# Graph attention over 6144 nodes on one core: adjacency in 12 KB rows, interleaved row blocks, and two of four probability tiles turned by the DMA crossbar

**Trace summary.** One profiled execution on the slowest core, in us unless ns is written; L12 is line 12 of the kernel. 1 busy time (PEld: TensorE's weight loads), 2 busy tenths in 40 slices (PEclk: granted clock), 3 DMA queues, 4 the chain that ended last, 5 costly groups with the idle time before them and its releaser, 6 DMA issues.

```text
span 1003.1 us, 20075 instructions
## 1 busy us (share of the span) xinstructions
PE 974.8 (97%) x7083; PEld 730.4 (73%) x7083; DVE 872.4 (87%) x1667; ACT 621.9 (62%) x1112; POOL 405.6 (40%) x798
## 2 busy tenths in 40 slices
PE   5869999999999999999999999999999999999998
PEld 3337777777777777777777777777777777777777
DVE  4999988988889989889888898898988889988874
ACT  4455666666666666666666666666666666666675
POOL 1143434435434434344354254442443543534233
PEclk9999999999999999999999999999999999999999
DMA  8577889788888898988888988898888988888833
GB/s 264 148 187 205 213 213 212 203 212 209 211 196 227 210 203 220 217 194 213 208 216 216 202 213 206 210 218 207 208 203 216 218 193 218 212 208 217 201 65 69
DMA packets 219605, 202.72 MB, mean 202 GB/s; under 512 B 157936, under 2 KB 182640, under 8 KB 219504
## 3 DMA queue, kind: packets, MB, share of 16 engines
q1 hardware_dynamic: 219504, 201.43, 81.9%
HBM read 160.50 MB, written 3.15 MB: 163 GB/s over the span
## 4 chain that ended last, share of the span: by engine, by line
PE 93%; DVE 4%; issue 1%; SPq 1%; DMA 1%; ACT 0%; DVEq 0%; ACTq 0%
PE ps_pt L422 18%; PE ps_out L445 12%; PE ps_out L447 12%; PE ps_out L446 12%; PE ps_scores L406 12%; PE ps_scores L408 12%; PE ps_scores L407 12%; DVE probs L671 2%; DVE adj_in L660 1%; DMA v_stage<-v 1%; PE ps_out L392 1%; SPq L246 1%; PE ps_out L460 1%; DVE v_lo L653 1%; PE ps_out L378 0%
## 5 line engine op out<-in xcount | busy, mean ns | idle before, releaser
L521 ACT CAST pt_hi<-ps_pt 128x512 f16<-128x512 f32 x432 | 252.0, 584 | 330.6 <-PE ps_pt L422 329.3
L691 DVE TENSOR_TENSOR pt_lo<-ps_pt,pt_hi 128x512 f16<-128x512 f32 x432 | 295.4, 685 | 104.1 <-ACT pt_hi L521 100.2
L671 DVE CUSTOM_DVE_ANT_0 probs<-ps_scores,adj_in,s_unscale 128x1024 f32<-128x1024 f32 x288 | 367.4, 1276 | 2.7 <-PE ps_scores L408 0.6
L529 ACT ACTIVATE probs<-probs,exp_bias 128x1024 f32<-128x1024 f32 x288 | 331.6, 1151 | 20.6 <-DVE exp_bias L685 20.6
L350 POOL CAST planes<-probs 128x256 f16<-128x256 f32 x288 | 107.1, 400 | 489.3 <-issue 474.8
L422 PEld LDWEIGHTS ps_pt<-ident,probs 128*128 128x128 f32 x1728 | 215.0, 141 | 82.9 <-DVE pt_lo L691 3.4
L422 PE MATMUL ps_pt<-ident,probs 128*128 128x128 f32 x1728 | 259.4, 273 | 2.2 <-DVE pt_lo L691 2.2
L447 PE MATMUL ps_out<-pt_lo,v_hi 128*128 128x256 f16 x864 | 235.5, 273 | 0.0
L446 PE MATMUL ps_out<-pt_hi,v_lo 128*128 128x256 f16 x864 | 235.5, 273 | 0.0
L445 PE MATMUL ps_out<-pt_hi,v_hi 128*128 128x256 f16 x864 | 235.5, 273 | 0.0
L406 PE MATMUL ps_scores<-ut_hi,h_hi 128*128 128x512 f16 x576 | 218.7, 380 | 15.5 <-DVE unit_max L671 10.6
(11 more groups left out here) (67 smaller groups left out, 620.6 us busy)
## 6 DMA issues: line engine op xcount, KB each, us to landing
adj_in<-adj SPq DMA_DIRECT2D x288, 512.0 KB, 4.4
x_ln<-x SPq DMA_DIRECT2D x24, 128.0 KB, 4.6
v_stage<-v SPq DMA_DIRECT2D x6, 512.0 KB, 7.2
x_res<-x SPq DMA_DIRECT2D x24, 128.0 KB, 3.1
y<-out_sb SPq DMA_DIRECT2D x24, 128.0 KB, 3.1
planes_t<-planes SPq DMA_TRANSPOSE x144, 4.9
w_sb<-w SPq DMA_DIRECT2D x1, 64.0 KB, 1.9
```

Of the source, the lines that this page charges most:

```text
L521: nc.scalar.copy(pt_hi[:, t % PT_RING], ps_pt[:, t % 2]).then_inc(pt_hi_done, 1)
L529: nc.scalar.activation(piece, piece, ACT.Exp, bias=exp_bias[:, b:b + 1], scale=1.0, accum_out=unit_sum[:, b, u:u + 1]).then_inc(exp_done[b ...
L671: nc.vector.tensor_tensor_reduce(out=probs[:, slot[j, b, u], :], in0=ps_scores[:, n % 2, :], in1=adj_in[:, n % ADJ_RING, :].bitcast(F32), ...
L691: nc.vector.tensor_tensor(pt_lo[:, t % PT_RING], ps_pt[:, t % 2], pt_hi[:, t % PT_RING], ALU.subtract).then_inc(pt_lo_done, 1)
```

**Starting point.**

| | us |
|---|---|
| time, median of 3 | 1004.62 (1004.36 to 1004.64) |
| profiled execution | 1004.92 |
| its span | 1003.1 |
| TensorE (PE) busy | 974.8 (97%) |
| VectorE (DVE) busy | 872.4 (87%) |
| ScalarE (ACT) busy | 621.9 (62%) |
| GpSimd (POOL) busy | 405.6 (40%) |
| main DMA queue, share of 16 engines' span | 81.9% |

**Task.**

```python
h = relu(layernorm(x))                        # x: (6144, 128) float32
anchor_adj = einsum('md,de,ne->mn', h, weight, input)   # input: (6144, 128), weight: (128, 128)
scores = where(adj > 0, anchor_adj, -2**32 + 1)         # adj: (6144, 6144) int32
out = x + softmax(scores / 0.07, axis=1) @ input
```

**Modification.** Row blocks are formed otherwise: block b of a group of 1024 rows has every eighth row, beginning with row b, so that eight blocks of x are one load with eight neighbouring rows (4 KB) on each partition. That load serves layer norm and the residual, where before each pair loaded x twice (`x_ln`, `x_res`). A pair's result leaves as two neighbouring rows (1 KB) per partition. The adjacency is loaded three units at a time (128 rows of 12 KB, 1.5 MB) through a ring of four such loads; the rows of one load lie eight rows apart in memory. Of the four tiles of every unit TensorE now turns two and the crossbar two, each in a DMA transpose of its own, with a ring of six plane buffers. The steps at which GpSimd splits, SyncE issues and TensorE multiplies those tiles move: the time from issuing a DMA transpose to the step that multiplies its tile goes from 7 steps to 10, and the copy-out comes four steps later. The staging buffers of the setup (`vt`, `v_stage`) move into slots of `probs` that are not used yet, with waits for them, and the splitting of v begins one step earlier and goes every second step, not every third.

```diff
@@ -26,13 +26,19 @@
 H_LIFT = 2.0 ** 8
 EXPONENT_BITS = 0x7F800000
-ADJ_RING = 6
+ADJ_RING = 4
+ADJ_UNITS = 3
 PT_RING = 4
-PLANE_RING = 3
+PLANE_RING = 6
+X_RING = 3
+X_BLOCKS = 8
+DMA_TILES = (2, 2)
 PROB_SLOTS = 16
 def gnn_attention(nc, x, adj, inp, weight, out):
@@ -51,27 +57,29 @@
     HALF = STEPS // 2
     CH_TILE = TILE // P
     PER_UNIT = UNIT // TILE
-    PE_TILES = 3
+    X_PAIRS = X_BLOCKS // 2
     EXP_A = HALF + 2
     EXP_B = STEPS
-    SPLIT = STEPS + 1
-    SEND = STEPS + 3
+    SPLIT = STEPS - 1
+    SEND = SPLIT + 2
     TURN = STEPS + 4
     PV_PE = TURN + 3
-    PV_DMA = STEPS + 10
-    COPY = PV_DMA + PER_UNIT * (UNITS - 1) + 2
+    PV_DMA = STEPS + 11
+    COPY = PV_DMA + PER_UNIT * UNITS + 1
     TURN_OUT = COPY + 2
     FINISH = TURN_OUT + 2
-    Q_TURN = 14
-    Q_SCALE = 15
+    Q_TURN = 17
+    Q_SCALE = 18
     END = STEPS * PAIRS + FINISH + 1
-    SPLIT_V = HALF + 3
+    SPLIT_V = HALF + 2
+    VT_SLOT = 4
+    V_SLOT = 10
     SCALE_STEPS = 7
     RSTD_STEPS = 6
     assert D == P and PAIRS >= 4 and N % UNIT == 0 and N // TILE == STEPS
     assert FINISH - 2 * STEPS <= Q_TURN < Q_SCALE < STEPS
-    assert (PV_DMA - PV_PE) % PER_UNIT == PE_TILES
+    assert (PV_DMA - PV_PE) % PER_UNIT == 0 and RB % X_BLOCKS == 0 and UNITS % ADJ_UNITS == 0
     def at(G, first, every, count):
...
@@ -80,13 +88,19 @@
             if odd == 0 and 0 <= k < count:
                 yield j, k
-    order = []
-    for j in range(PAIRS):
-        for u in range(UNITS):
-            for a in range(PER_UNIT):
-                order.append((STEPS * j + PER_UNIT * u + (PV_PE + a if a < PE_TILES else PV_DMA), j, u, a))
-    order.sort()
+    def crosses(u, a):
+        return a >= PER_UNIT - DMA_TILES[u % 2]
+    tiles = [(j, u, a) for j in range(PAIRS) for u in range(UNITS) for a in range(PER_UNIT)]
+    pe_tiles = [k for k in tiles if not crosses(*k[1:])]
+    dma_tiles = [k for k in tiles if crosses(*k[1:])]
+    pe_tile = {k: t for t, k in enumerate(pe_tiles)}
+    dma_tile = {k: d for d, k in enumerate(dma_tiles)}
+    order = sorted((STEPS * j + (PV_DMA if crosses(u, a) else PV_PE) + PER_UNIT * u + a, j, u, a)
+                   for j, u, a in tiles)
     place = {(j, u, a): p for p, (_, j, u, a) in enumerate(order)}
...
@@ -113,15 +127,13 @@
         def sem(name):
             return ctx.enter_context(nc.semaphore(name))
-        v_stage = sb("v_stage", [P, N], F32)
         v_hi = sb("v_hi", [P, N], F16)
         v_lo = sb("v_lo", [P, N], F16)
-        vt = sb("vt", [P, N], F32)
         ut_hi = sb("ut_hi", [P, N], F16)
         ut_lo = sb("ut_lo", [P, N], F16)
         probs = sb("probs", [P, PROB_SLOTS, UNIT], F32)
-        adj_in = sb("adj_in", [P, ADJ_RING, UNIT], I32)
+        adj_in = sb("adj_in", [P, ADJ_RING, ADJ_UNITS, UNIT], I32)
         planes = sb("planes", [P, PLANE_RING, 2, CH_TILE, 2, P], F16)
         planes_t = sb("planes_t", [P, PLANE_RING, 2, CH_TILE, 2 * P], F16)
         pt_hi = sb("pt_hi", [P, PT_RING, CH_TILE, 2, P], F16)
...
@@ -214,15 +224,20 @@
         block = ctx.enter_context(nc.Block())
-        def rows(j):
-            return slice(j * 2 * P, (j + 1) * 2 * P)
-        def block_rows(j, b):
-            return slice((2 * j + b) * P, (2 * j + b + 1) * P)
-        def pe_tile(j, u, a):
-            return (j * UNITS + u) * PE_TILES + a
+        vt = probs[:, VT_SLOT:VT_SLOT + UNITS, :].rearrange("p u n -> p (u n)")
+        v_stage = probs[:, V_SLOT:V_SLOT + UNITS, :].rearrange("p u n -> p (u n)")
+        def blocks_of(rows):
+            return rows.rearrange("(t p b) n -> t b p n", p=P, b=X_BLOCKS)
+        def pairs_of(rows):
+            return rows.rearrange("(t p q b) d -> t q p b d", p=P, q=X_PAIRS, b=2)
+        def x_pair(j):
+            b = 2 * (j % X_PAIRS)
+            return x_in[:, j // X_PAIRS % X_RING, b:b + 2, :]
         def ps_vt(h):
             return ps_pt[:, h % 2].rearrange("p c b m -> p (c b m)")
@@ -236,10 +251,11 @@
...
@@ -247,49 +263,48 @@
                              inp.rearrange("(c p) d -> p c d", p=P)[:, u * cu:(u + 1) * cu, :]
                              ).then_inc(v_loaded[u], 16)
-            def load_adj(n):
-                j, b, u = n // (2 * UNITS), n % (2 * UNITS) // UNITS, n % UNITS
-                s = n % ADJ_RING
-                if n >= ADJ_RING:
-                    sp.wait_ge(masked_done, n - ADJ_RING + 1)
-                sp.dma_start(adj_in[:, s, :], adj[block_rows(j, b), u * UNIT:(u + 1) * UNIT]
+            def load_adj(k):
+                block, first = k * ADJ_UNITS // UNITS, k * ADJ_UNITS % UNITS * UNIT
+                s = k % ADJ_RING
+                if k >= ADJ_RING:
+                    sp.wait_ge(masked_done, ADJ_UNITS * (k - ADJ_RING + 1))
+                sp.dma_start(adj_in[:, s].rearrange("p t n -> p (t n)"),
+                             blocks_of(adj)[block // X_BLOCKS, block % X_BLOCKS, :, first:first + ADJ_UNITS * UNIT]
                              ).then_inc(adj_loaded[s], 16)
-            def turn_planes(j, u):
-                n = UNITS * j + u
-                s = n % PLANE_RING
-                sp.wait_ge(plane_lo_done, n + 1)
-                if n >= PLANE_RING:
-                    sp.wait_ge(pv_done, place[(n - PLANE_RING) // UNITS, (n - PLANE_RING) % UNITS, PE_TILES] + 1)
+            def turn_planes(j, u, a):
+                d = dma_tile[j, u, a]
+                s = d % PLANE_RING
+                sp.wait_ge(plane_lo_done, d + 1)
+                if d >= PLANE_RING:
+                    sp.wait_ge(pv_done, place[dma_tiles[d - PLANE_RING]] + 1)
                 sp.dma_start_transpose(planes_t[:, s].rearrange("p h c (b m) -> p (h c b) m", m=P),
                                        planes[:, s].rearrange("p h c b k -> p (h c b k)")
                                        ).then_inc(planes_turned[s], 16)
             def store_out(j):
                 sp.wait_ge(out_ready, j + 1)
-                sp.dma_start(out[rows(j), :].rearrange("(b p) d -> p b d", p=P), out_sb[:]).then_inc(out_stored, 16)
-            def load_x_res(j):
-                if j >= 1:
-                    sp.wait_ge(out_ready, j)
-                sp.dma_start(x_res[:], x[rows(j), :].rearrange("(b p) d -> p b d", p=P)).then_inc(x_res_loaded, 16)
-            load_x_ln(0)
+                sp.dma_start(pairs_of(out)[j // X_PAIRS, j % X_PAIRS], out_sb[:]).then_inc(out_stored, 16)
+            load_x(0)
             sp.dma_start(w_sb[:], weight).then_inc(w_loaded, 16)
             for u in range(UNITS):
                 load_v(u)
-            for n in range(ADJ_RING):
-                load_adj(n)
+            for k in range(ADJ_RING):
+                load_adj(k)
             for G in range(END):
                 j, g = divmod(G, STEPS)
-                if G % 2 == 0 and ADJ_RING <= G // 2 + ADJ_RING - 1 < 2 * UNITS * PAIRS:
-                    load_adj(G // 2 + ADJ_RING - 1)
-                for jj, u in at(G, SEND, PER_UNIT, UNITS):
-                    turn_planes(jj, u)
-                if g == 0 and j + 1 < PAIRS:
-                    load_x_ln(j + 1)
-                for jj, _ in at(G, FINISH - STEPS, 1, 1):
-                    load_x_res(jj)
+                k, odd = divmod(G - 1, 2 * ADJ_UNITS)
+                if odd == 0 and ADJ_RING <= k + ADJ_RING - 1 < 2 * UNITS // ADJ_UNITS * PAIRS:
+                    load_adj(k + ADJ_RING - 1)
+                for a in range(PER_UNIT):
+                    for jj, u in at(G, SEND + a, PER_UNIT, UNITS):
+                        if crosses(u, a):
+                            turn_planes(jj, u, a)
+                t, odd = divmod(j + 3, X_PAIRS)
+                if g == 0 and odd == 0 and 1 <= t and X_PAIRS * t < PAIRS:
+                    load_x(t)
                 for jj, _ in at(G, FINISH + 1, 1, 1):
                     store_out(jj)
...
@@ -338,19 +353,19 @@
                 nc.gpsimd.tensor_tensor(h_lo[:, j % 2, :], h_full[:], h_hi[:, j % 2, :], ALU.subtract
                                         ).then_inc(h_lo_done, 1)
-            def split_planes(j, u):
-                n = UNITS * j + u
-                s = n % PLANE_RING
+            def split_planes(j, u, a):
+                d, n = dma_tile[j, u, a], UNITS * j + u
+                s = d % PLANE_RING
                 pool.wait_ge(exp_done[0], n + 1)
                 pool.wait_ge(exp_done[1], n + 1)
-                if n >= PLANE_RING:
-                    pool.wait_ge(planes_turned[s], 16 * (n // PLANE_RING))
-                for b in range(2):
-                    p = probs[:, slot[j, b, u], PE_TILES * TILE:].rearrange("p (c k) -> p c k", c=CH_TILE)
+                if d >= PLANE_RING:
+                    pool.wait_ge(planes_turned[s], 16 * (d // PLANE_RING))
+                for b in range(2):
+                    p = probs[:, slot[j, b, u], a * TILE:(a + 1) * TILE].rearrange("p (c k) -> p c k", c=CH_TILE)
                     nc.gpsimd.tensor_copy(planes[:, s, 0, :, b, :], p).then_inc(plane_hi_done, 1)
```

(113 more changed lines are left out.)

**Outcome.** Change in run time: -3.8%.

| | before | after |
|---|---|---|
| time, median, us | 1004.49 | 965.83 (965.5 to 966.79) |
| ratio after to before | | 0.962 (0.9603 to 0.9637) |
| span of the profiled execution, us | 1003.1 | 964.2 |
| one pair of row blocks, middle of the kernel, us | 39.56 | 37.78 |

The kernel is 38.7 us faster. (Before is the median of four executions here, of three above.) The last line of the table is the time from a pair's first score matmul to the next pair's, read from the starts of those instructions in the trace.

The account below looks back on a forecast made before the run. TensorE was taken as the bound: 1004.6 us less 60 for the tiles taken from it, plus 7 for the two ends, gave 952 us; 4 us more for late planes gave 956 us, range 942 to 1000.

Parts of the forecast that it names:

- The main cause: Whole kernel: TensorE bounds; 144 of its 432 tiles leave it at 0.42 us each, 60 us, all on the path.
- The DMA term: Per pair: 38.6 us of packet time against about 36.8 us, expected to fit closely; late planes cost 4 us more.
- its rival: DMA engines saturate at about the present mixture's cost: 42.8 us a pair, about 1045 us; chance of slower 0.16.
- The hope in longer rows: DMA loads: longer rows should take less per byte, helping the close fit; no size of its own given.
- The two ends: Drain: GpSimd's 4.3 us a unit against TensorE's 3.5, later copy-out, 6 us lost; start: larger x load, 1 us.
- GpSimd's size: Whole kernel: GpSimd gains 310 us to about 716 us; per pair about 30 us of 37, holding except in the drain.

**Why the prediction was right in its direction, and which steps missed.**

The forecast was 956 us, with a range of 942 to 1000; the kernel takes 965.83 us.

**The main cause was named rightly: TensorE bounds, and turns fewer tiles.** TensorE was busy in every microsecond of the middle of the kernel before, and the change takes 144 of its 432 groups of four transposes away. The trace has a matmul start every 0.109 us there, so a group is 0.436 us (the forecast took 0.42 from a rounded share of the chain) and all of them are 62.8 us. Two runs show that this is the gain. With one crossbar tile of four put back and all else of the change kept, the kernel took 1006.85 us and a pair of row blocks 39.56 us, as before the change. With two crossbar tiles and a scheduling stop removed (next point), it took 947.22 us and a pair 36.94 us, exactly six groups less.

**The missing term: a stop of TensorE once a pair.** The forecast had no wait of TensorE on VectorE, and this is the step that failed. TensorE turns the next pair's normalised rows (h) in the PSUM buffer from which VectorE makes the result of a finished pair. The change moves that write of the result four steps later and the transposes of h only three, so one step stays between them where there were two. TensorE, now with less to do per step, comes there before VectorE is done and starts those transposes 0.94 us after its previous matmul, not 0.11 us: 0.83 us, in 21 pairs, 17 us. Moving the transposes one step later took the time from 965.83 to 947.22 us. With one crossbar tile the same single step was enough, if barely: the write ended 0.32 us before the transposes started, and 0.15 us is how close they follow it where TensorE waits. There TensorE is slower (39.56 us a pair) and VectorE's mask operation shorter (691 against 842 ns). Which of the two matters more was not tried apart. So the change as made realises 38.7 us of gain, and a single constant holds back nearly half as much again.

**The DMA term was too large: 4 us forecast for late planes, none measured outside the drain.** The only two waits of TensorE for planes, 1.7 us together, come at 957.6 and 959.5 us, after the last score, where GpSimd had split those tiles last; they belong to the drain below. The forecast summed packet times to 38.6 us for a pair, and its rival took such a sum as a limit and ended at 1045 us. The size of the sum was near: the packets filled 1.06 of the window, 40 us for a pair of 37.78. What failed is the reading of it as a limit. A packet's time in the records is no occupancy. The same packets in one pair of the trace, by size:

```
packet bytes   before: count, median ns, mean ns     after: count, median ns, mean ns
256            6144, 18, 28.3                        12283, 18, 24.3
512            768, 27, 27.8                         -
1024           -                                     128, 46, 46
4096           1536, 159, 209.5                      128, 159, 273.0
12288          -                                     505, 462, 590.8
```

The mean lies well above the median, and for the 256-byte packets of the transposes it fell from 28.3 to 24.3 ns while twice as many ran (31.6 to 24.9 ns over all pairs from 160 to 900 us). Since the times add up to more than the window, part of what is counted as busy is overlap. By medians, as an estimate, the pair after needs 12,283 x 18 + 505 x 462 + 128 x (46 + 159) ns over 16 engines, 30.0 us of 37.78. The traffic agrees with such a reserve: the middle of the kernel moves 263 GB/s, while the first loads of the same kernel, 12 KB rows with no transposes among them, moved 433 GB/s for 10 us at a share that was no higher (columns: window, its length, busy of PE, PEld, DVE, ACT and POOL, PE clock, DMA share, GB/s):

```profile
17.50:27.50 10.00, 6.82 (x23) 3.38 (x23) 4.23 (x13) 3.50 (x6) 0.00 (x0) 0.86 1.02 433
```

In those loads a 12 KB packet took 463 ns on average, which is the median of the middle (462) and not its mean (591). The Trainium skill, DMA: Bandwidth & Descriptors, section Where 436 GB/s comes from, puts the ceiling of the 16 ports at 435 GB/s; those loads come up to it. A ceiling for loads and transposes together was not reached in any run, so none is shown.

**The hope in longer rows was idle.** The forecast let longer rows help the second crossbar tile fit. They are cheaper by the means, 591 ns for 12 KB against 3 x 209 ns. But with the adjacency back in 4 KB rows the kernel took 965.74 us, and with every row as before 966.67 us. Even with the stop removed, rows as before gave 948.0 us against 947.22. With one crossbar tile, the lighter traffic (71.8% of the span, before 81.9%) came with 1006.85 us, 2.2 us more than before the change. So the layout of the rows is worth nothing in time, and the number of crossbar tiles carries the gain. The parts that make room for the second tile (x loaded once, six plane buffers, the later multiplication, the setup's buffers inside `probs`) were never taken out beside it, so whether it needs each of them is not shown.

**The two ends: 7 us forecast, about 6 found.** In the drain GpSimd was named as the bound, at 6 us. The chain of waits shows it: its plane operations run back to back for 23 us, and the last DMA transpose adds 3.0 us. From the start of the last score matmul to the end takes 35.7 us, before 35.6, though seven groups of transposes (3.05 us) are gone, so what is lost is 3.2 us. At the start TensorE's wait for the weights grew from 3.3 to 5.1 us, as the larger load of x now lies ahead of them, and the third pair begins at 98.9 us, before at 98.4, though five groups ahead of it are gone: the 2.2 us that they free are lost there, and 0.5 us more. TensorE waits for VectorE in that stretch, up to 80 us; VectorE was busy for 28.8 of the 30 us from 60 to 90 us. The granted clock was 0.92 from 30 to 60 us, before 1.00; what that cost was not tried apart.

**How near the number came.** The kernel is 10 us above the forecast. From the third pair to the last score TensorE has 132 groups less, 57.6 us, and that stretch is only 39.6 us shorter: the stop, and little else, cost 18 us there. Against it stand the transposes, worth 2.8 us more than forecast, 4 us for late planes that did not come, and 1 us less at the ends. That the sum is off by 10 and not by 18 us is partly luck.

**GpSimd's size.** The forecast took it to 716 us; it is 743.1, as its operations got longer (400 to 474 ns, 677 to 727 ns) beside VectorE. It did not set the time in the middle: with the stop removed TensorE was busy there for all 36.90 us of a pair.

**What to carry to other kernels.**

When the bounding engine gets faster, look at every place where another engine hands it something with little slack in the schedule: list the pairs of "written at step n, needed at step n+k" and check each k against the new length of a step. A DMA share near or above 1.0, summed from packet times, does not by itself show that the DMA engines are full: it was above 1.0 both at 263 and at 433 GB/s. Look whether anything waits for a landing, and compare median with mean packet time. When a change has several parts, put them back one at a time: here the number of crossbar tiles carried the gain, and the new layout of the rows, which touches much code, carried none.

**What was not expected of the hardware.**

VectorE's mask operation (one SBUF source, SBUF destination, 1024 float32) went from 691 ns to 842 ns on average when GpSimd's busy time went from 40% to 77% of the span, and GpSimd's own operations grew by 7 to 19%. Two things rose together, GpSimd's work and the DMA traffic, and the single operations tell them apart. Of the 288 mask operations 3 met one of GpSimd's operations on the planes before, 206 do in the kernel after. The 82 that meet none take 693 ns on average there, the 163 that run beside them for more than half of their time 903 ns. With the traffic heavier still (all rows as before and the transposes of h one step later, a share of 102.9% of the span) the 82 that meet none took 687 ns, so it is GpSimd and not the DMA. GpSimd's casts with no mask operation beside them took 400 ns in the kernel after, its subtractions 672 ns. With one crossbar tile and the new steps 3 of 288 met, and the mask took 691 ns. VectorE's operations with one operand in PSUM did not move: the masking add was 1276 ns and is 1279, the subtraction 685 and 684. The Trainium skill, GPSIMD Engine Reference, section Key points, says that GpSimd shares its SBUF interfaces with VectorE and contends with instructions in a 2-port mode or with two SBUF inputs. Of these operations only the mask can fall under that rule, if it runs in such a mode, which the trace does not name (it took 691 ns for as many elements as the masking add did in 1276); that it alone suffers agrees with the rule.

The engines' packet times can add up to more than the span: 102.9% over the whole kernel with all rows short, and 1.08 in the window of one pair, with no engine waiting there for a landing.
